# ScalarE's rounding of the second and third image's taps, moved from behind its first rounding of an image to behind the second level's last exponential

## The chip, the cores and the metric

The kernel runs on the 8 cores of one Trainium2 chip. Each core computes one of the eight images (128 channels, 24 x 24 points) by itself; no core waits for another. The time is that of the slowest core, in microseconds (us).

## The reference, cut to what matters

Four layers follow each other. The first two are not touched. The third ("level 2" in the names) and the heart of the fourth ("level 3") are:

```python
# level 2: attention over the 576 points, then the residual
q, k, v = Wq @ x2 + bq, Wk @ x2 + bk, Wv @ x2 + bv        # 16, 16, 128 channels
x3 = alpha[0] * (v @ softmax(q.T @ k, axis=-1).T) + x2
# level 3: two 3x3 convolutions of x3, an attention on each, a 3x3 convolution of both results
xs = relu(bn(conv3x3(x3, w_sam)))
sam = gamma_sam * (v3 @ softmax(q3.T @ k3, axis=-1).T) + xs   # q3, k3, v3 from xs
xc = relu(bn(conv3x3(x3, w_cam)))
cam = gamma_cam * (softmax(xc @ xc.T / 24) @ xc) + xc
out = conv3x3(concat(sam, cam), w_out)
```

## The kernel before, in words

**The convolutions.** TensorE multiplies in a format with fewer bits (`F32R`), so a product of two fp32 arrays is made as three: high x high (`hh`), low weight x high image (`lh`) and high weight x low image (`hl`), where high is the array rounded and low is the array minus its high part. The convolution with `w_sam` (`conv 0`, function `direct`, 54 matmuls in `ps_C`, line L1386) takes the nine taps as they are, once for rows 12 to 23 of the image and once for rows 0 to 11. The other three convolutions (`w_cam` on x3, `w_out` on sam and on cam) are done along the rows in a transformed form (Winograd, function `winograd`, line L1409): from each image of x3, sam and cam (`n` = 0, 1, 2, the first, second and third image) come four half-width images, `wino_in[n][i]`, by one addition or subtraction each (line L477, on VectorE or GpSimd); from each of the three sets of taps come four sets `wino_h[:, n, i]` with their low parts `wino_l[:, n, i]`.

**Who prepares the taps.** Sets 0 and 3 of an image are taps as they are: ScalarE rounds them (`round_taps(n)`, L670, two instructions for an image, only waiting for the DMA of the taps). Sets 1 and 2 are sums: GpSimd makes them (`wino_middle(n)`, five instructions, L598 to L602). The four low parts are subtractions on GpSimd (`wino_lows(n)`, L611), which wait for ScalarE's two rounded sets of that image (`wino_out_hi[n]`).

**The order.** Every engine runs its queue strictly in the order of the program. Two strings of steps written by hand, `FOUR_HEADS` and `LATE`, set the order of the attention and convolution steps for TensorE, VectorE and ScalarE; a step's letter is the PSUM bank pair it uses. GpSimd has an order of its own, written out in its block: `wino_middle(0)`, `wino_lows(0)`, `wino_middle(1)`, `wino_lows(1)`, `wino_inputs(0)` (two of the four transformed images of x3: `wino_in[0][1]` and `wino_in[0][0]`), `wino_middle(2)`, `wino_lows(2)`, and then two transformed images each of sam and of cam.

**The part of `LATE` around the change:** `... pv1 2 0 2 D, conv 0 42, qk 3 0 A, conv 0 12, conv 1 8, qk 3 1 B, vT1 3 0 D, conv 1 10, max1 3 0 A, es1 3 0, max1 3 1 B, ...`. `st1 2 ...` are the score products of level 2, whose exponentials ScalarE takes (`exps1`, L765); `pv1 2 ...` are the products with the values (TensorE, L1475), after which VectorE writes x3 as high, full and low (`attended`, L1033 and L1037) and two transformed images (L477); `qk 3` are the queries and keys of level 3 from xs, in two parts; ScalarE rounds them (`qk_high`, L740) and VectorE writes them with their low parts into `q_stack1` and `k_stack1` (`stack`, L985); `max1 3 0` is the first score product of level 3 for the maxima (TensorE), which waits for both parts; VectorE takes the maxima (L994), ScalarE the exponentials for the sums (L748). Between these steps ScalarE rounds the transformed images of x3 (`round_inputs(0, ...)`, L793), VectorE subtracts to get their low parts (L1055), and ScalarE takes the batch norms with the relu (`relu(0, part)`, L776). In the trace one name stands for all that shares a buffer: `q_stack`, `k_stack` and `probs` hold level 3's arrays and the transformed images too, `x_h`, `x_f`, `x_l` are x3's high, full and low parts. Products that go through the small helper `one` have its line, L1156.

Of the kernel before, what the change touches and what calls it, by code (L numbers as in the profile page):

```python
# [230 lines left out]
def program(nc, x, weights, conv_w, out):  # L231
    with ExitStack() as ctx:
# [23 lines left out]
        def wait_full(eng, use, part=None):  # L256

            t = uses[use]
            eng.wait_ge(t.full, t.filled_before + (t.fills if part is None else part))
            return t  # L260
# [9 lines left out]
        def w(name):  # L270
            at, rows, cols = COLS[name]
            return wts[0:rows, at:at + cols]
# [140 lines left out]
        def query_half(g):  # L413

            first, last = CHUNKS[LATE_CHUNKS[g][0]], CHUNKS[LATE_CHUNKS[g][-1]]
            return slice(first[0], sum(last))

        def key_pair(i):

            return [j for j in (2 * i, 2 * i + 1) if j < NC]  # L420
# [8 lines left out]
        def of_level(kind, *of):  # L429

            return [s for s in late_order if s[0] == kind and s[1:1 + len(of)] == of]
# [13 lines left out]
        def ends_half(step):  # L445

            return step[0] == "pv1" and of_level(*step[:3])[-1] == step

        def halves_done(step):

            last = [of_level("pv1", step[1], g)[-1] for g in range(2)]
            return sorted(last, key=late_order.index).index(of_level(*step[:3])[-1]) + 1
# [19 lines left out]
        def wino_taps(n, kx):  # L472
            return conv_f[:, 1 + n].rearrange("p (y x) o -> p y x o", y=KSIZE)[:, :, kx, :]
# [163 lines left out]
        def _(act):  # L637
# [28 lines left out]
            def round_taps(n):  # L666

                act.wait_ge(conv_loaded[1 + n], 16)
                for i, kx in ((0, 0), (3, 2)):
                    s.activation(wino_h[:, n, i], wino_taps(n, kx), ACT.Copy).then_inc(wino_out_hi[n], 1)  # L670
# [39 lines left out]
            def values(t, dst, scale=1.0):  # L710

                s.activation(dst[:, 0:NC - 1, 0:C], t.flat[:, 0:(NC - 1) * C].rearrange("p (c o) -> p c o", o=C),
                             ACT.Copy if scale == 1.0 else ACT.Identity, scale=scale if scale == 1.0 else scale[0:128])\
                    .then_inc(t.drained, 1)
                s.activation(dst[0:TAIL, NC - 1, 0:C], t.flat[0:TAIL, (NC - 1) * C:NC * C],
                             ACT.Copy if scale == 1.0 else ACT.Identity, scale=scale if scale == 1.0 else scale[0:TAIL])\
                    .then_inc(t.drained, 1)
# [18 lines left out]
            def qk_high(n, p):  # L736

                at, wide = pieces[n][p]
                t = wait_full(act, ("qk", n, p))
                s.activation(qkh[:, at:at + wide], t.flat[:, 0:wide], ACT.Identity,  # L740
                             scale=w("lo_rows") if n == 2 else lo_rows3[:],
                             bias=qk2_lo_b[:] if n == 2 else zero[:]).then_inc(hi_ready[n], 1)

            def sums1(n, c):
                rows = CHUNKS[c][1]
                t = wait_full(act, ("max1", n, c))
                act.wait_ge(nrm1_ready[n], of_level("max1", n).index(("max1", n, c)) + 1)
                s.activation(t.ap[0:rows, :, 0:NH], t.ap[0:rows, :, 0:NH], ACT.Exp, bias=nrm1[0:rows, c:c + 1],  # L748
                             accum_out=sum1[0:rows, c:c + 1])                    .then_inc(sum1_ready[n] if c in (last_sum(n, 0), last_sum(n, 1)) else t.drained, 1)

            def logs1(n, g):
                for c in LATE_CHUNKS[g]:
                    if c != last_sum(n, g):
                        wait_drained(act, ("max1", n, c))
                act.wait_ge(sum1_ready[n], of_level("ln1", n).index(("ln1", n, g)) + 1)
                act.wait_ge(stack1_set, STACK1_SET)
                of, log, _ = small_columns(n, g)
                s.activation(log, sum1[:, of], ACT.Ln).then_inc(log1_ready[n], 1)

            def exps1(n, g, i):  # L760
                of = key_pair(i)
                rows = CHUNKS[of[-1]][1]
                t = wait_full(act, ("st1", n, g, i))
                cols = query_half(g)
                s.activation(probs1[0:rows, of[0]:of[-1] + 1, cols], t.ap[0:rows, 0:len(of), 0:cols.stop - cols.start],  # L765
                             ACT.Exp).then_inc(t.drained, 1)

            def relu(which, part):

                if which == 0:  # L770
                    t = wait_full(act, ("conv", 0), part + 1)
                    src, dst, done = part_of(t, part), xs, t.drained
                else:
                    wait_drained(act, ("wino", 1, 0, 3), part + 2)
                    src, dst, done = points(y, part), xc, xc_ready
                s.activation(points(dst, part), src, ACT.Relu, bias=bn_off[:, which:which + 1],  # L776
                             scale=bn_inv[:, which:which + 1]).then_inc(done, 1)

            def copy_m2(which):
                t = wait_full(act, ("wino", which, 1, 2))  # L780
                s.activation(m2[:], t.ap[:, 1, 0:NH], ACT.Copy).then_inc(t.drained, 1)

            def channel_exps():
                t = wait_full(act, ("gram",))
                act.wait_ge(cbias_ready, 1)
                s.activation(cexp[:], t.flat[:, 0:C], ACT.Exp, bias=cbias[:], scale=N ** -0.5, accum_out=csum[:])\
                    .then_inc(t.drained, 1)

            def round_inputs(n, of=WINO[1:]):

                for i in of:
                    act.wait_ge(wino_in_whole[n][i], 1)
                    s.activation(wino_in_h[n][i], wino_in[n][:, i], ACT.Copy).then_inc(wino_in_hi[n][i], 1)  # L793
# [15 lines left out]
            done = [0] * 2  # L809
            for step in late_order:  # L810
                if step == ("vT1", 3, 1):
                    wait_full(act, ("pv1", 2))
                    values(wait_full(act, ("vT1", 3)), vT1, w("gamma3"))
                elif step[0] == "es1":
                    sums1(*step[1:])
                elif step[0] == "ln1":
                    logs1(*step[1:])
                elif step[0] == "st1":
                    exps1(*step[1:])
                elif step[0] == "relu1":  # L820
                    for part in range(len(PARTS)):
                        relu(1, part)
                elif step[0] == "qk":
                    qk_high(*step[1:])
                    round_inputs(0, WINO[2:3] if step[2] == 0 else WINO[3:])
                elif step[0] == "ycT":
                    values(wait_full(act, step), ycT)
                elif step[0] == "gram":
                    channel_exps()
                elif ends_half(step) and halves_done(step) == 2:  # L830
                    round_inputs(step[1] - 2, WINO[1:2])
                elif step[0] == "PcT":
                    t = wait_full(act, step)
                    s.activation(cprobT[:], t.flat[:, 0:C], ACT.Copy).then_inc(t.drained, 1)
                    round_inputs(1, WINO[2:])
                elif step[0] == "conv" and step[1] < 2:
                    which = step[1]
                    if not any(done):
                        for n in (1, 2):
                            round_taps(n)  # L840
                    before, done[which] = done[which], done[which] + step[2]
                    if which == 0:
                        for part in range(before // PRODUCTS, done[0] // PRODUCTS):
                            if part == 0:
                                act.wait_ge(bn_ready, 1)
                            relu(0, part)
                    elif before < WINO_HALF <= done[1]:
                        copy_m2(1)
# [303 lines left out]
        def _(pe):  # L1152
# [27 lines left out]
            for c, (_, rows) in enumerate(CHUNKS):  # L1180
                if c in (0, 3):
                    wait_drained(pe, ("x12T",), 1 if c == 0 else 2)
                ins = mm(t.ap[0:K0, 0, 0:M0], x12T[0:rows, c, 0:K0], x12T[0:rows, c, K0:], start=c == 0, stop=c == NC - 1)
# [377 lines left out]
```

## Time and profile before

| | |
|---|---|
| runs of the kernel | 117.81, 116.50 us; median 117.16 us |
| the profiled execution | 116.33 us |
| its span on the slowest core (core 2) | 114.5 us |
| spans of the eight cores | 111.5 to 114.5 us |
| mean granted TensorE clock | 0.952 (core 2) to 0.985 (cores 1 and 7) |
| busy on core 2 | PE 101.0 us, DVE 72.4, ACT 60.0, POOL 57.7 |

A span is from a core's first to its last instruction; the time of an execution lies 1.8 us over the span of its slowest core. PE is TensorE's matmuls, DVE VectorE, ACT ScalarE, POOL GpSimd. All times inside the kernel are us from the start of that core's span.

### The profile page before, as it was taken

What the parts mean: (1) busy time and instruction counts of PE and PEld (TensorE: products, weight loads), DVE (VectorE), ACT (ScalarE), POOL (GpSimd) and SP (SyncE); (2) the same over time, 40 slices, a digit from 0 to 9 for tenths busy, and PEclk for the clock granted to TensorE, in tenths of its full rate; (3) what the DMA queues carried; (4) which work ended last, traced back from release to release, by engine and by line L of the source; (5) the groups of instructions that cost most, each with busy time, mean ns of one, the idle gap of its engine ahead of it and who ended that gap; (6) DMA issues with size and microseconds to landing.
All of it is one profiled execution on the core that took longest, in us unless ns stands there. A gap on an engine that the chain in (4) does not pass through costs nothing.

```text
span 114.5 us, 1885 instructions; the slowest of 8 cores (111.5 to 114.5 us)
## 1 busy us (share of the span) xinstructions
PE 101.0 (88%) x630; PEld 74.3 (65%) x630; DVE 72.4 (63%) x169; ACT 60.0 (52%) x120; POOL 57.7 (50%) x60
## 2 busy tenths in 40 slices
PE   6985999799988999999589999959389799999990
PEld 2544655567866546567438799947369787779980
DVE  6572156799989834468977091069885621599951
ACT  4085244999988885024878108233185538251410
POOL 8970001199893158029999703999791000333300
PEclk9999599999999999999999999999955899999998
DMA  2598992044400000000000000000000000000002
GB/s 65 159 155 242 268 309 93 9 99 107 103 3 0 0 6 0 0 0 6 0 0 0 0 0 0 9 0 0 0 0 0 0 0 0 6 0 3 0 0 103
DMA packets 3225, 5.00 MB, mean 44 GB/s; under 512 B 1424, under 2 KB 2064, under 8 KB 3216
## 3 DMA queue, kind: packets, MB, share of 16 engines
q1 hardware_dynamic: 2928, 4.57, 15.3%
q10 hardware_dynamic: 288, 0.31, 1.0%
q8 instruction: 5, 0.08, 0.3%
q14 instruction: 4, 0.03, 0.1%
HBM read 3.70 MB, written 0.29 MB: 35 GB/s over the span
## 4 chain that ended last, share of the span: by engine, by line
PE 62%; DVE 12%; ACT 9%; issue 6%; POOL 5%; DMA 4%; ACTq 0%; DVEq 0%; POOLq 0%
PE ps_D L1475 8%; PE ps_A L1156 8%; PE ps_C L1409 7%; PE ps_C L1156 7%; PE ps_D L1156 6%; PE ps_B L1156 6%; PE ps_D L1409 4%; DMA wts<-weights 4%; POOL wino_l L611 3%; PE ps_C L1312 3%; PE ps_B L1312 2%; DVE k_stack L1055 2%; PE ps_D L1215 2%; PE ps_C L1330 1%; DVE nrm L994 1%
## 5 line engine op out<-in xcount | busy, mean ns | idle before, releaser
L793 ACT ACTIVATE q_stack<-probs 128x312 fp32r<-128x312 f32 x8 | 3.7, 463 | 15.5 <-DVE probs L477 12.9
L1475 PE MATMUL ps_D<-probs,vT 128*128 128x256 f32 (+1 forms) x40 | 11.2, 410 | 0.6 <-ACT probs L765 0.6
L1055 DVE TENSOR_TENSOR k_stack<-probs,q_stack 128x312 fp32r<-128x312 f32 x10 | 7.3, 746 | 6.5 <-POOL probs L477 6.2
L611 POOL TENSOR_TENSOR wino_l<-conv_f,wino_h 128x384 fp32r<-128x384 f32 x6 | 6.0, 1004 | 6.2 <-ACT wino_h L670 5.4
L1475 PEld LDWEIGHTS ps_D<-probs,vT 128*128 128x128 f32 x40 | 7.0, 189 | 2.6 <-ACT probs L765 1.0
L477 POOL TENSOR_TENSOR probs<-sam_f 128x312 f32<-128x312 f32 x2 | 2.0, 996 | 12.9 <-DVE sam_f L1040 12.9
L573 POOL TENSOR_TENSOR q_stack<-pair_sums,qk_parts 32x576 fp32r<-32x576 f32 x4 | 5.6, 1408 | 4.9 <-ACT pair_sums L702 4.6
L504 POOL TENSOR_TENSOR pair_sums<-probs 128x576 f32<-128x576 f32 x3 | 4.7, 1582 | 5.6 <-ACT probs L729 5.5
L601 POOL TENSOR_TENSOR wino_h<-pair_sums,conv_f 128x384 fp32r<-128x384 f32 x6 | 6.4, 1069 | 0.2
L602 POOL TENSOR_TENSOR pair_sums<-pair_sums,conv_f 128x384 f32<-128x384 f32 x6 | 6.3, 1046 | 0.0
L1156 PE MATMUL ps_A<-ones 128*128 128x512 bf16 x15 | 5.3, 518 | 1.0 <-DVE minus_half L865 1.0
L611 POOL TENSOR_TENSOR wino_l<-pair_sums,wino_h 128x384 fp32r<-128x384 f32 x6 | 5.9, 1010 | 0.0
L504 DVE TENSOR_TENSOR pair_sums<-probs 128x576 f32<-128x576 f32 x5 | 3.7, 776 | 3.3 <-ACT probs L729 3.3
L1409 PE MATMUL ps_C<-q_stack,wino_h 128*128 128x288 f32 x24 | 5.5, 345 | 0.2 <-ACT q_stack L793 0.2
L1156 PE MATMUL ps_A<-q_stack,k_stack 98*128 98x288 f32 (+4 forms) x20 | 5.4, 342 | 0.2 <-ACT probs L729 0.2
L1409 PE MATMUL ps_C<-k_stack,wino_h 128*128 128x288 f32 x21 | 4.6, 330 | 1.0 <-DVE k_stack L1055 1.0
L1409 PE MATMUL ps_C<-q_stack,wino_l 128*128 128x288 f32 x24 | 5.3, 329 | 0.0
L557 POOL TENSOR_TENSOR rstd<-var_eps,minus_half 128x1 f32<-128x1 f32 x1 | 0.6, 570 | 9.2 <-DVE var_eps L914 9.2
L729 ACT ACTIVATE probs<-ps_D 128x576 f32<-128x576 f32 x7 | 4.6, 651 | 0.9 <-PE ps_D L1156 0.8
L1409 PEld LDWEIGHTS ps_C<-q_stack,wino_h 128*128 128x128 f32 x24 | 4.2, 223 | 0.5 <-ACT q_stack L793 0.4
L953 DVE TENSOR_REDUCE nrm<-ps_C 128x1 fp32r<-128x576 f32 (+1 forms) x6 | 4.5, 746 | 0.1
L1409 PEld LDWEIGHTS ps_C<-k_stack,wino_h 128*128 128x128 f32 x21 | 3.6, 213 | 1.4 <-DVE k_stack L1055 1.2
(315 smaller groups left out, 291.9 us busy)
## 6 DMA issues: line engine op xcount, KB each, us to landing
conv_f<-conv_w SPq DMA_DIRECT2D x4, 576.0 KB, 10.8
k_stack<-qk_parts SPq DMA_DIRECT2D x12, 72.0 KB, 2.0
wts<-weights SPq DMA_DIRECT2D x1, 461.0 KB, 6.8
probs<-x SPq DMA_DIRECT2D x1, 288.0 KB, 3.4
out<-probs SPq DMA_DIRECT2D x2, 144.0 KB, 1.8
wts<-weights ACTq DMA_DIRECT2D x1, 208.5 KB, 4.8
wts<-weights SPq DMA_DIRECT2D x1, 128.0 KB, 2.5
wts<-weights SPq DMA_DIRECT2D x2, 64.0 KB, 3.3
```

The source lines that it names most:

```text
L504: engine.tensor_tensor(pair_sums[:, g, i, 2 * t:2 * t + 2, :], first, second, ALU.add)\
L573: g.tensor_tensor(q_stack[2 * HD:SH, h, :], q_full[own], q_hi[own].bitcast(F32), ALU.subtract)\
L601: g.tensor_tensor(wino_h[:, n, i], both, g1, op).then_inc(wino_mid_hi[n], 1)
L602: g.tensor_tensor(wino_f[n][:, i], both, g1, op).then_inc(wino_f_ready[n], 1)
L611: g.tensor_tensor(wino_l[:, n, i], whole, wino_h[:, n, i].bitcast(F32), ALU.subtract)\
L729: s.activation(probs[0:rows, j, 2 * two:2 * two + 2, g * NH:(g + 1) * NH], t.ap[0:rows, :, 0:NH], ACT.Exp, scale=HD ** -0.5).then_inc(t.dr ...
L953: v.tensor_reduce(nrm[0:rows, h, c:c + 1], t.ap[0:rows, :, 0:NH], AX.XY, ALU.max, negate=True)\
L1055: v.tensor_tensor(wino_in_l[n][i], wino_in[n][:, i], wino_in_h[n][i].bitcast(F32), ALU.subtract)\
L1156: return mm(ap, lhsT, rhs, start=True, stop=True)
L1312: ins = mm(t.ap[h * HD:(h + 1) * HD, 0, 0:NH], vT[:, j, h * HD:(h + 1) * HD], probs[:, j, h, g * NH:(g + 1) * NH], start=products[0] == (" ...
L1409: ins = mm(t.ap[:, use.index(i, 2) - 2, 0:NH], (wino_l if kind[0] == "l" else wino_h)[:, n, i, ky, :], (wino_in_l if kind[1] == "l" else w ...
L1475: ins = mm(y_cols(n, cols.start, cols.stop), vT1[:, j, :], probs1[:, j, cols], start=products[0] == ("pv1", n, g, j), stop=products[-1] == ...
```

## The change

In ScalarE's program the call of `round_taps(1)` and `round_taps(2)` (four instructions of one row of taps each) moves. It stood at the first `conv` step, that is, behind `round_inputs(0, WINO[1:2])`, which waits for a transformed image of x3. It now stands right behind the exponential of the last `st1 2` step (`st1 2 1 2`), ahead of that wait.

```diff
                 elif step[0] == "st1":
                     exps1(*step[1:])
+                    if step == of_level("st1", 2)[-1]:
+                        for n in (1, 2):
+                            round_taps(n)
...
                 elif step[0] == "conv" and step[1] < 2:
                     which = step[1]
-                    if not any(done):
-                        for n in (1, 2):
-                            round_taps(n)
                     before, done[which] = done[which], done[which] + step[2]
```

On ScalarE, between the last two exponentials of level 2 and the rounded keys of level 3, the order before is (L793 rounds `wino_in[0][2]`, the four L670 are the taps, L776 is the relu of the first part of `conv 0`, L740 `qk_high(3, 0)`):

```order
L765 ACTIVATE probs<-ps_C 128x2x320
L765 ACTIVATE probs<-ps_A 64x320
L793 ACTIVATE q_stack<-probs 128x312
L670 ACTIVATE wino_h<-conv_f 128x384 x4
L776 ACTIVATE probs<-ps_C,bn_off,bn_inv 128x288
L740 ACTIVATE qkh<-ps_A,zero,lo_rows 128x288
```

and now, with what each instruction waits for:

```order
L765 ACTIVATE probs<-ps_C 128x2x320 [waits C_full]
L765 ACTIVATE probs<-ps_A 64x320 [waits A_full]
L670 ACTIVATE wino_h<-conv_f 128x384 [waits conv_loaded2]
L670 ACTIVATE wino_h<-conv_f 128x384
L670 ACTIVATE wino_h<-conv_f 128x384 [waits conv_loaded3]
L670 ACTIVATE wino_h<-conv_f 128x384
L793 ACTIVATE q_stack<-probs 128x312 [waits wino_in_whole02]
L776 ACTIVATE probs<-ps_C,bn_off,bn_inv 128x288 [waits C_full,bn_ready]
L740 ACTIVATE qkh<-ps_A,zero,lo_rows 128x288 [waits A_full]
```

The four roundings have changed places with the wait for the transformed image; nothing else on ScalarE moves, and no other engine's queue changes. On GpSimd, whose first L611 below waits for two of the four roundings (`wino_out_hi1`), the order before and now is this one (`D_drained` is x3 written, `wino_in_lo03` the last low part of x3's transformed images):

```order
L602 TENSOR_TENSOR pair_sums<-pair_sums,conv_f 128x384
L611 TENSOR_TENSOR wino_l<-conv_f,wino_h 128x384 [waits wino_out_hi1,wino_f_ready1,wino_mid_hi1]
L611 TENSOR_TENSOR wino_l<-pair_sums,wino_h 128x384 x2
L611 TENSOR_TENSOR wino_l<-conv_f,wino_h 128x384
L477 TENSOR_TENSOR probs<-x_f 128x312 [waits D_drained]
L477 TENSOR_TENSOR probs<-x_f 128x312
L598 TENSOR_TENSOR pair_sums<-conv_f 128x384 [waits conv_loaded3]
L601 TENSOR_TENSOR wino_h<-pair_sums,conv_f 128x384 [waits wino_sum2]
L602 TENSOR_TENSOR pair_sums<-pair_sums,conv_f 128x384
L601 TENSOR_TENSOR wino_h<-pair_sums,conv_f 128x384
L602 TENSOR_TENSOR pair_sums<-pair_sums,conv_f 128x384
L611 TENSOR_TENSOR wino_l<-conv_f,wino_h 128x384 [waits wino_f_ready2,wino_out_hi2,wino_mid_hi2,wino_in_lo03]
```

None of these rows moved; the wait in the second is released by instructions that stand elsewhere now. On VectorE the order before and now is, from x3's last high part to the first maxima of level 3:

```order
L1033 SCALAR_TENSOR_TENSOR x_f<-ps_D,abv,x 128x11x24
L1037 TENSOR_TENSOR x_l<-x_f,x_h 128x11x24 [waits x3_hi,D_drained]
L477 TENSOR_TENSOR q_stack<-x_f 128x312 [waits D_drained]
L477 TENSOR_TENSOR probs<-x_f 128x312
L1055 TENSOR_TENSOR k_stack<-probs,q_stack 128x312 [waits wino_in_whole01,wino_in_hi01]
L1055 TENSOR_TENSOR k_stack<-probs,q_stack 128x312 [waits wino_in_whole02,wino_in_hi02]
L985 SCALAR_TENSOR_TENSOR q_stack<-ps_A,qkh 64x288 [waits qk3_hi_ready,A_full]
L985 SCALAR_TENSOR_TENSOR k_stack<-ps_A,qkh 64x288
L477 TENSOR_TENSOR probs<-x_f 128x312 [waits D_drained]
L1055 TENSOR_TENSOR k_stack<-probs,q_stack 128x312 [waits wino_in_whole00,wino_in_hi00]
L985 SCALAR_TENSOR_TENSOR k_stack<-ps_B,qkh 64x288 [waits qk3_hi_ready,B_full]
L985 SCALAR_TENSOR_TENSOR q_stack<-ps_B,qkh 64x288
```

Here too no row moved; `wino_in_whole01` and `wino_in_whole00` are GpSimd's two L477 above.

## Rows read from the trace of the kernel before

**Rows 1.** The page's first part: busy us and share of the span, core 2

```profile
PE 101.0 (88%) x630; PEld 74.3 (65%) x630; DVE 72.4 (63%) x169; ACT 60.0 (52%) x120; POOL 57.7 (50%) x60
```

**Rows 2.** The cores: span and mean granted clock of some

```profile
core 2: 114.5 us, clock 0.952
...
core 5: 112.9 us, clock 0.970
...
core 7: 111.5 us, clock 0.985
```

**Rows 3.** Chain that ended last, core 2, 66 to 84: start, length, what

```profile
68.81 0.40 DVE probs L477
...
69.23 0.46 ACT q_stack L793
69.70 0.84 ACT wino_h L670 x2
...
70.70 3.95 POOL wino_l L611 x4
74.65 1.38 POOL probs L477 x2
...
76.28 1.28 DVE k_stack L1055
```

**Rows 4.** ScalarE in order of time, core 2

```profile
62.93 0.43 ACT L765 ACTIVATE probs<-ps_A 64x320 f32<-64x320 f32 x1
...
69.61 1.75 ACT L670 ACTIVATE wino_h<-conv_f 128x384 fp32r<-128x384 f32 x4
71.26 0.57 ACT L776 ACTIVATE probs<-ps_C,bn_off,bn_inv 128x288 f32<-128x288 f32 x1
72.98 0.59 ACT L740 ACTIVATE qkh<-ps_A,zero,lo_rows 128x288 fp32r<-128x288 f32 x1 [1.14 <-PE ps_A L1156]
```

**Rows 5.** GpSimd in order of time, core 2

```profile
64.26 1.00 POOL L602 TENSOR_TENSOR pair_sums<-pair_sums,conv_f 128x384 f32<-128x384 f32 x1
70.70 1.02 POOL L611 TENSOR_TENSOR wino_l<-conv_f,wino_h 128x384 fp32r<-128x384 f32 x1 [5.44 <-ACT wino_h L670]
...
79.35 1.26 POOL L601 TENSOR_TENSOR wino_h<-pair_sums,conv_f 128x384 fp32r<-128x384 f32 x1
```

**Rows 6.** VectorE in order of time, core 2

```profile
65.63 0.54 DVE L1033 SCALAR_TENSOR_TENSOR x_h<-ps_D,abv,x 128x312 fp32r<-128x312 f32 x1 [3.22 <-PE ps_D L1475]
...
66.66 0.48 DVE L1037 TENSOR_TENSOR x_l<-x_f,x_h 128x312 fp32r<-128x312 f32 x1
...
77.48 0.44 DVE L985 SCALAR_TENSOR_TENSOR q_stack<-ps_A,qkh 64x288 fp32r<-64x288 f32 x1
...
79.66 1.29 DVE L1055 TENSOR_TENSOR k_stack<-probs,q_stack 128x312 fp32r<-128x312 f32 x1
...
81.84 0.47 DVE L1055 TENSOR_TENSOR k_stack<-probs,q_stack 128x312 fp32r<-128x312 f32 x1
...
99.55 1.01 DVE L477 TENSOR_TENSOR probs<-sam_f 128x312 f32<-128x312 f32 x1
```

**Rows 7.** TensorE in order of time, core 2

```profile
72.29 0.65 PE L1156 MATMUL ps_A<-probs,wts 128*128 128x288 f32 x2
...
76.41 0.53 PE L1409 MATMUL ps_C<-k_stack,wino_h 128*128 128x288 f32 x2 [0.97 <-DVE k_stack L1055]
77.14 0.72 PE L1156 MATMUL ps_B<-probs,wts 128*128 128x288 f32 x2 [0.21 <-ACT probs L776]
...
82.07 0.50 PE L1156 MATMUL ps_A<-k_stack,q_stack 96*128 96x288 f32 x2 [2.10 <-DVE q_stack L985]
```

**Rows 8.** TensorE, core 7, the first maxima product of level 3

```profile
80.48 0.50 PE L1156 MATMUL ps_A<-k_stack,q_stack 96*128 96x288 f32 x2 [2.09 <-DVE q_stack L985]
```

**Rows 9.** Windows of core 2, then of core 7: busy, PEclk (granted clock), DMA

```profile
84.00:88.00 4.00, 3.66 (x15) 3.56 (x16) 2.66 (x8) 3.10 (x10) 2.27 (x3) 0.50 0.00 0
...
84.00:88.00 4.00, 3.88 (x27) 3.36 (x25) 3.60 (x10) 3.12 (x10) 0.71 (x1) 0.94 0.00 0
```

## The prediction

> **What bounds the kernel now.** The page's first part comes first: TensorE's matmuls are busy for 101.0 of 114.5 us, nearly twice as long as ScalarE and GpSimd [rows 1]. So a gain has to be idle time of TensorE that goes, or a clock that comes back. TensorE in order of time shows where it idles late in the program: 0.97 us before the matmul at 76.41, 0.21 before 77.14, and 2.10 before the first maxima product of level 3 at 82.07 [rows 7]. The chain of waits, read backwards from there, tells why: VectorE's low parts at 76.28, behind GpSimd's two transformed images at 74.65 (1.38 us), behind GpSimd's four low parts of the second image's taps at 70.70 (3.95 us), behind two of ScalarE's roundings at 69.70 (0.84 us), behind the rounding of a transformed image at 69.23, which waits for VectorE's subtraction at 68.81 [rows 3]. The low parts of these taps aren't needed before the convolution of sam, near 100 us; they are on the chain only because the two transformed images stand behind them in GpSimd's queue.
>
> The engines' own rows confirm it. ScalarE's last exponential of level 2 starts at 62.93 and takes 0.43 us, so ScalarE is free at 63.36; the four roundings start at 69.61 [rows 4]. They wait for nothing but the DMA of the taps, which other instructions on GpSimd read long before. GpSimd ends its sums at 64.26 + 1.00 = 65.26 and idles 5.44 us until the roundings [rows 5].
>
> **ScalarE's side of the change.** Four roundings take 1.75 us in a row [rows 4]. Moved to 63.36 they end at 65.11, inside idle time of ScalarE that lasts until 69.23: the instruction behind them waits for VectorE's result at 68.81 + 0.40 [rows 3]. No work is added and nothing is queued behind them that could have run. Cost: nothing; if that cover were gone it would be at most 1.75 us. The first relu no longer has the roundings ahead of it. Before it started at 71.26, and TensorE took up the first queries-and-keys product at 72.29 [rows 4, 7], so by itself an earlier relu gives TensorE nothing.
>
> **GpSimd's side.** The second image's two roundings are done at about 63.36 + 0.88 = 64.2, before GpSimd's sums end. Its four low parts then start at 65.3, not 70.70: 5.4 us earlier. They last 3.95 us alone [rows 3], that is until 69.2. The two transformed images need x3 in full, which VectorE has some 0.8 us ahead of 68.81, at about 68.0 (its last low part and an L477 lie between). So they would start at 69.2 and not 74.65.
>
> **What is late next: VectorE beside GpSimd.** These 3.95 us now lie over VectorE's most urgent instructions, from x3's high part at 65.63 to the subtraction that ended at 69.21 [rows 6, 3]. A VectorE instruction with two arrays from SBUF is slow while GpSimd adds or subtracts: L1055 took 1.29 us at 79.66 and 0.47 at 81.84, the first while GpSimd's L601 ran, the second while it was idle; L477 took 1.01 beside GpSimd's shorter instruction at 99.55. GpSimd pays as well, 1.26 us at 79.35 for what takes 1.00 [rows 5, 6]. One with an array from PSUM and only one from SBUF doesn't suffer: L985 took 0.44 at 77.48 beside the same GpSimd code [rows 6]. Up to the first rounding VectorE has four of the former kind (L1037 twice, L477 twice) and four of the latter (L1033). Bounds: nothing if they miss GpSimd's instructions, and 4 x (1.29 - 0.48) = 3.2 us if each pays in full. GpSimd's instructions are shorter for the last two, and there is one GpSimd instruction or part of one for each, so I take 2.7 us: VectorE's second L477 ends at 71.9, not 69.2.
>
> The Trainium skill ("SBUF — State Buffer", section "Who interferes with whom") states it as an exclusive lock: a VectorE instruction with two SBUF inputs and a GpSimd instruction that reads SBUF shut each other out, whoever starts first, and one with at most one SBUF input is untouched. The rows of L1055, L477 and L985 agree with that. Read strictly, VectorE would wait for a whole GpSimd instruction (1.00) and then need its own 0.47, so 1.47 for each; four would cost 4.0 instead of 3.2 us and the gain would be about 0.5 us smaller than the sum below. The row has 1.29, and the measurement is used.
>
> **The new chain, with core 2's times.** ScalarE rounds at 71.9 to 72.4 and takes the relu until 73.0. TensorE reaches the product behind it at 72.3 and so waits some 0.7 us (bounds: 0 with no slowing, 1.2 with all of it). x3's first low part, needed by the third group of matmuls at 68.9, comes at 67.9 at worst, and needs no wait. Before, it worked from that product at 72.29 to the pause that ended at 76.41, that is until 75.44, 3.15 us for the product, 12 direct matmuls and six of `conv 1 8` [rows 7]; from 73.0 this gives 76.15. The last two of `conv 1 8` follow without the pause, since the low part they need is done at 73, and are issued in 0.27 (half of the 0.53): 76.4. The second relu (0.57) no longer stands behind a wait for GpSimd; the direct matmuls end near 75.3 (an estimate: two thirds of the 3.15 us), so it ends near 75.9 and isn't waited for. The second queries-and-keys product is at 76.4 instead of 77.14 and its rounding ends at 77.7 (0.69 + 0.59 behind, as at 72.29 and 72.98 [rows 4, 7]). Meanwhile VectorE does two low parts until 74.3, the first stack (two L985, 0.9) until 75.2, one L477 and one L1055 until 77.7 with GpSimd's sums of the third image beside them (1.25 each), and the second stack until 78.7. A maxima product could start at 78.8. TensorE's own queue takes longer: before, from the product at 77.14 to the beginning of the pause, 82.07 - 2.10 = 79.97, it was 2.8 us [rows 7], now from 76.4 until 79.2. So the maxima product starts at **79.1 to 79.2 instead of 82.07; I take 3.0 us**. With no slowing of VectorE TensorE's queue gives 72.3 + 3.15 + 0.27 + 2.8 = 78.5 (3.6 us); with the full one, 79.7 (2.4 us). These are the two ends.
>
> **The clock.** Core 2 has a granted clock of 0.50 from 84 to 88, core 7 has 0.94 there [rows 9]; on both the clock fell to 1.2 GHz soon after the pause of 2.1 us. From the start of the maxima product to the end of the span core 2 needs 114.5 - 82.07 = 32.4 us, core 7 needs 111.5 - 80.48 = 31.0 [rows 2, 7, 8]. The longer stretch at 1.2 GHz costs 1.4 us. The short one costs nothing visible, since the exponentials and maxima lead there. The change takes away 3.3 us of pauses (0.97 + 0.21 + 2.10 [rows 7]) and adds one of 0.7 and, between the first maxima products, some that TensorE's half clock filled before. I expect the long stretch to go: **1.4 us**. The bounds are 0 and 1.4.
>
> **Sum.** 3.0 + 1.4 = 4.4 us; core 2's span goes from 114.5 to 110.1. Core 5, whose span is 112.9 without the long stretch, goes to 109.9, so core 2 or one like it stays the slowest. The profiled execution took 116.33 and would take 111.9; the median of the two runs shown is 0.8 above that execution, and against it I predict 117.16 - 4.4 = **112.8 us**. Spread between executions (116.50 to 117.81) adds 0.7 either way: 111.3 to 114.1 with the two ends.
>
> **Rivals.**
>
> The clock stays down. The pauses that are left or new (0.7 us ahead of the product at 73, the ones between the maxima products) still let one core of eight fall to 1.2 GHz for long. For it: the metric takes the worst of eight cores, and core 2 is already late by 1.6 us at the maxima product against core 7 [rows 7, 8]. Then only 3.0 us are gained: 114.2, 113.5 to 115.0.
>
> The contention eats more. Were GpSimd's sums of the third image and VectorE's low parts to slow each other throughout, so that the stack ends 1.5 us later than in my sum, 1.5 us is gained and the clock isn't: 115.7. Against it: VectorE's L985 isn't slowed, and GpSimd's five sums end before 78.
>
> Slower. The place is VectorE's L1033, four instructions that make x3 high and full. L1033 reads PSUM, one SBUF array and one column of scalars from SBUF; if the scalars count as a second input, these four are slowed too, 0.8 us each, 3.2 more, and the first one delays TensorE's convolution directly. ScalarE's relu then ends near 76.5, TensorE stands still for 4 us, the stack ends near 82.5, and the long pause brings the low clock back twice: 117.2 + 0.4 + 1.4 = 119. It decides from the point where VectorE's work up to the second L477 takes over 6 us longer than now. Against it speaks L985's 0.44; its form with a scalar column isn't in the overlap.
>
> It doesn't do what it says. GpSimd's first low part also waits for its own sums and might be held by something the trace puts down to ScalarE; then 117.2. Against it: it started right behind the second rounding [rows 3, 5].
>
> Better than forecast. VectorE is slowed little, and no core comes late to the maxima product as core 2 did by 82.07 - 80.48 = 1.6 us: then the slowest span is near core 7's 111.5 - 3.6 = 107.9 and the time, with spread, 110 to 111.
>
> **How the numbers follow.** Forecast 0.57, clock stays down 0.23, better than forecast 0.06, contention eats more 0.07, no effect 0.03, slower 0.04. The range leaves out no effect, slower and most of contention: 110.8 to 115.0. About 2% (2.3 us, so 114.8) is what a measurement of this kernel tells from no change. Below it lie forecast, better and most of clock stays down: 0.85. Within it contention, no effect and the rest: 0.11. Slower 0.04.
>
> **What would show it.** On ScalarE, the four L670 right behind the last L765 and idle time behind them; on GpSimd, L611 at 65.3 with no idle time ahead and L477 near 69.7; on VectorE, L1037 and L477 of 0.9 to 1.3 us where they took 0.48, L1033 still 0.54, and no long idle time before the first L1055; on TensorE, a new wait of under 1.2 us before the product at 73, none before `conv 1`'s low-image matmuls, a pause of under 0.7 us before the first maxima product (core 2: near 79), and no long stretch at a clock of 0.50 behind it. The prediction is wrong if VectorE's L1033 is slowed, if the wait at 73 is over 2 us, or if that stretch stays.

## The result and the profile after

| | before | after |
|---|---|---|
| median of all executions | 116.76 us (10: 115.64 to 120.82) | 111.45 us (11: 110.38 to 114.23) |
| ratio | | 0.956, interval 0.951 to 0.961 |
| spans of the eight cores, profiled execution | 111.5 to 114.5 us | 107.0 to 109.7 us |
| granted clock | 0.952 to 0.985 | 0.984 to 1.000 |

The ratio compares undisturbed executions only, so it isn't quite the quotient of the medians. The forecast was 4.4 us less than a median of 117.16 us, that is 112.8 us in a range of 110.8 to 115.0; 4.4% is 5.1 us, and the changed kernel's median is 111.45 us. The changed kernel was timed twice more beside other kernels: 0.960 (0.953 to 0.967) and 0.958 (0.950 to 0.966).

ScalarE in order of time after the change, core 2 (the core that [rows 4] show):

```profile
62.91 0.43 ACT L765 ACTIVATE probs<-ps_A 64x320 f32<-64x320 f32 x1
63.24 1.75 ACT L670 ACTIVATE wino_h<-conv_f 128x384 fp32r<-128x384 f32 x4
71.77 0.47 ACT L793 ACTIVATE q_stack<-probs 128x312 fp32r<-128x312 f32 x1 [6.77 <-DVE probs L477]
72.14 0.57 ACT L776 ACTIVATE probs<-ps_C,bn_off,bn_inv 128x288 f32<-128x288 f32 x1
73.62 0.59 ACT L740 ACTIVATE qkh<-ps_A,zero,lo_rows 128x288 fp32r<-128x288 f32 x1 [0.91 <-PE ps_A L1156]
```

The four roundings stand directly behind the last exponential, in the same 1.75 us, with 6.77 us of idle time behind them. GpSimd on the same core, against [rows 5]:

```profile
64.27 1.00 POOL L602 TENSOR_TENSOR pair_sums<-pair_sums,conv_f 128x384 f32<-128x384 f32 x1
65.40 1.00 POOL L611 TENSOR_TENSOR wino_l<-conv_f,wino_h 128x384 fp32r<-128x384 f32 x1
66.35 2.25 POOL L611 TENSOR_TENSOR wino_l<-pair_sums,wino_h 128x384 fp32r<-128x384 f32 x2
68.56 1.01 POOL L611 TENSOR_TENSOR wino_l<-conv_f,wino_h 128x384 fp32r<-128x384 f32 x1
69.53 1.86 POOL L477 TENSOR_TENSOR probs<-x_f 128x312 f32<-128x312 f32 x2
```

The idle 5.44 us are gone; the transformed images come at 69.53 and not 74.61. What that costs VectorE stands in its rows, against [rows 6]:

```profile
65.61 0.54 DVE L1033 SCALAR_TENSOR_TENSOR x_h<-ps_D,abv,x 128x312 fp32r<-128x312 f32 x1 [3.21 <-PE ps_D L1475]
66.07 0.54 DVE L1033 SCALAR_TENSOR_TENSOR x_f<-ps_D,abv,x 128x312 f32<-128x312 f32 x1
66.64 1.08 DVE L1037 TENSOR_TENSOR x_l<-x_f,x_h 128x312 fp32r<-128x312 f32 x1
...
68.56 1.31 DVE L1037 TENSOR_TENSOR x_l<-x_f,x_h 128x264 fp32r<-128x264 f32 x1
69.79 1.01 DVE L477 TENSOR_TENSOR q_stack<-x_f 128x312 fp32r<-128x312 f32 x1
70.72 1.01 DVE L477 TENSOR_TENSOR probs<-x_f 128x312 f32<-128x312 f32 x1
71.66 2.51 DVE L1055 TENSOR_TENSOR k_stack<-probs,q_stack 128x312 fp32r<-128x312 f32 x2
```

L1033 keeps its 0.54 us with GpSimd at work beside it; L1037 and L477, 0.43 to 0.48 before, take 1.01 to 1.31. VectorE has its second L477 done 2.5 us later than before, but no longer waits for GpSimd behind it. TensorE, against [rows 7]:

```profile
72.86 0.72 PE L1156 MATMUL ps_A<-probs,wts 128*128 128x288 f32 x2 [0.43 <-ACT probs L776]
...
75.94 0.43 PE L1409 MATMUL ps_C<-k_stack,wino_h 128*128 128x288 f32 x2
76.20 0.65 PE L1156 MATMUL ps_B<-probs,wts 128*128 128x288 f32 x2
...
78.79 0.42 PE L1156 MATMUL ps_A<-k_stack,q_stack 96*128 96x288 f32 x2
...
80.99 0.53 PE L1156 MATMUL ps_A<-k_stack,q_stack 96*128 96x288 f32 x2 [0.84 <-ACT ps_A L748]
```

The three pauses of 0.97, 0.21 and 2.10 us are gone, one of 0.43 is new, and the maxima product starts at 78.79 instead of 82.07. Behind it TensorE waits 0.84 us for ScalarE's exponentials, where it had waited 0.55 us before. The windows of the changed kernel's core 2 from 80 to 84 and from 82 to 86 (PE busy, granted clock, DMA):

```profile
80.00:84.00 4.00, 2.89 (x20) 1.00 0.00 0
82.00:86.00 4.00, 3.73 (x26) 1.00 0.00 0
```

In [rows 9] this core had a granted clock of 0.50 from 84 to 88; the two windows here cover the same distance behind the maxima product.

**A measure that is steadier than the time.** Cores come to this place 63 to 67 us into their span, differently in each execution. So each trace was cut in two: the *front*, from VectorE's first L1033 (x3's first high part) to the start of the first maxima product of level 3, and the *tail* from there to the end of the span. Worked out from rows like the ones above, for all eight cores of each profiled execution:

| kernel | front | tail | cores with a stretch of 1.2 GHz within 10 us of the maxima product | ratio of the times |
|---|---|---|---|---|
| before | 16.42 to 16.44 | 31.0 to 32.8 | 8 | 1 |
| after | 13.15 to 13.20 | 30.8 to 31.1 | 0 | 0.956 |
| only the second image's taps early | 13.88 to 13.99 | 30.8 to 31.1 | 0 | 0.961 |
| only the third image's taps early | 16.42 to 16.45 | 32.2 to 33.0 | 8 | 1.000 |
| before, GpSimd's transformed images first | 13.33 to 13.36 | 30.8 to 30.9 | 0 | 0.969 |
| before, TensorE kept busy in the pause | 16.44 to 16.45 | 30.9 to 31.2 | 0 | 0.990 |
| after, GpSimd's transformed images first | 12.59 to 12.60 | 30.9 to 31.2 | 0 | 0.958 |
| the same, GpSimd's later work held back | 12.49 to 12.51 | 30.8 to 31.2 | 0 | 0.952, 0.954 |
| after, third image's taps behind the relu | 13.02 to 13.19 | 30.8 to 31.2 | 0 | 0.955 |
| held back, all taps behind the relu | 12.50 to 12.51 | 30.8 to 31.1 | 0 | 0.953 |

The change takes 16.43 - 13.17 = 3.3 us from the front, and, core by core, between nothing (core 1) and 2.0 us (core 6) from the tail, depending on how long a core's clock was down before.

### The profile page after: what moved, and what is told of

The parts are those of the page before. It is cut to its first block and busy times, and to the rows that moved or that the text cites. A ratio compares the mean times of both kernels' runs of the same rounds, so it can differ in the third digit from the quotient of the medians.

```text
span 109.7 us, 1885 instructions; the slowest of 8 cores (107.0 to 109.7 us)
## 1 busy us (share of the span) xinstructions
PE 98.3 (90%) x630; PEld 71.7 (65%) x630; DVE 74.8 (68%) x169; ACT 59.9 (55%) x120; POOL 58.4 (53%) x60
## 5 line engine op out<-in xcount | busy, mean ns | idle before, releaser
L793 ACT ACTIVATE q_stack<-probs 128x312 fp32r<-128x312 f32 x8 | 3.7, 460 | 12.6 <-DVE probs L477 12.5
L477 POOL TENSOR_TENSOR probs<-sam_f 128x312 f32<-128x312 f32 x2 | 2.0, 995 | 11.4 <-DVE sam_f L1040 11.4
L611 POOL TENSOR_TENSOR wino_l<-conv_f,wino_h 128x384 fp32r<-128x384 f32 x6 | 6.0, 1001 | 2.1 <-DVE k_stack L1055 1.8
L611 POOL TENSOR_TENSOR wino_l<-pair_sums,wino_h 128x384 fp32r<-128x384 f32 x6 | 6.2, 1051 | 0.0
L1409 PE MATMUL ps_C<-q_stack,wino_h 128*128 128x288 f32 x24 | 4.8, 310 | 0.2 <-ACT q_stack L793 0.2
L1409 PE MATMUL ps_C<-q_stack,wino_l 128*128 128x288 f32 x24 | 4.6, 295 | 0.0
L1156 PE MATMUL ps_D<-q_stack,k_stack 98*128 98x288 f32 (+1 forms) x18 | 4.2, 315 | 0.3 <-DVE q_stack L1010 0.3
L1156 PEld LDWEIGHTS ps_A<-ones 128*128 128x128 bf16 x15 | 1.8, 124 | 3.6 <-issue 1.9
L729 ACT ACTIVATE probs<-ps_A 128x576 f32<-128x576 f32 (+1 forms) x6 | 3.9, 647 | 0.5 <-PE ps_A L1156 0.2
```

What stands on the lines that cost most here:

```text
L611: g.tensor_tensor(wino_l[:, n, i], whole, wino_h[:, n, i].bitcast(F32), ALU.subtract)\
L729: s.activation(probs[0:rows, j, 2 * two:2 * two + 2, g * NH:(g + 1) * NH], t.ap[0:rows, :, 0:NH], ACT.Exp, scale=HD ** -0.5).then_inc(t.dr ...
L1156: return mm(ap, lhsT, rhs, start=True, stop=True)
L1409: ins = mm(t.ap[:, use.index(i, 2) - 2, 0:NH], (wino_l if kind[0] == "l" else wino_h)[:, n, i, ky, :], (wino_in_l if kind[1] == "l" else w ...
```

## The experiments

**Which pair of taps does it.** First, only `round_taps(1)` at the early place, `round_taps(2)` back at the old one:

```diff
                     if step == of_level("st1", 2)[-1]:
-                        for n in (1, 2):
-                            round_taps(n)
+                        round_taps(1)
...
                     which = step[1]
+                    if not any(done):
+                        round_taps(2)
```

> Only the second image's taps (round_taps(1)) are rounded behind level 2's last exponential; the third image's stay behind the first rounding of a transformed image. My theory: the whole front gain comes from GpSimd's first low part of the second image's taps starting at 65 instead of 70, so this kernel does what the full change does: 0.956 of the kernel before (0.950 to 0.962), the maxima product of level 3 some 13.2 us behind VectorE's first high part of x3 (16.4 before). Rival, that ScalarE's own order counts (relu and roundings behind 1.75 us of taps): two of four roundings are still ahead of the relu, so only half or less of the gain, 0.975 to 0.98.

Measured: ratio 0.961 (0.952 to 0.971), median 111.05 us; front 13.95. GpSimd behaved as expected, but 0.8 us of the front were missing. GpSimd, ScalarE and then TensorE of this kernel, in order of time (x3's first high part starts at 63.95 on this core):

```profile
63.65 1.00 POOL L611 TENSOR_TENSOR wino_l<-conv_f,wino_h 128x384 fp32r<-128x384 f32 x1
...
70.01 0.46 ACT L793 ACTIVATE q_stack<-probs 128x312 fp32r<-128x312 f32 x1 [7.50 <-DVE probs L477]
70.38 0.92 ACT L670 ACTIVATE wino_h<-conv_f 128x384 fp32r<-128x384 f32 x2
71.21 0.57 ACT L776 ACTIVATE probs<-ps_C,bn_off,bn_inv 128x288 f32<-128x288 f32 x1
...
71.93 0.72 PE L1157 MATMUL ps_A<-probs,wts 128*128 128x288 f32 x2 [1.15 <-ACT probs L776]
```

The two roundings left in place (0.83 us until the relu starts) now stand between VectorE's late L477 and the relu that TensorE waits for, 1.15 us instead of 0.43. So my theory, that the front gain comes from GpSimd alone, fell in part: the rest comes from ScalarE's own order. The time doesn't show this, since the intervals of this ratio and of the full change's overlap; the front does, which is 0.7 to 0.8 us longer on every core.

**The other half.** `round_taps(2)` early and `round_taps(1)` at the old place (the same diff with the numbers changed).

> Only the third image's taps (round_taps(2)) are rounded early; the second image's stay behind the rounding of the transformed image. My theory: GpSimd still waits until some 70.1 (0.9 us less than before at most, since the second image's pair keeps its place directly behind the wait: nothing at all), so 1.00 of the kernel before (0.99 to 1.005), with the long idle time before GpSimd's L611 still there. Rival (ScalarE's order): 0.975 to 0.98, like the other half.

Measured: ratio 1.000 (0.995 to 1.006), median 116.30 us; front 16.43, as before. GpSimd, ScalarE and TensorE of this kernel, on a core that reaches x3's first high part 0.05 us earlier than in [rows 6]:

```profile
64.25 0.98 POOL L602 TENSOR_TENSOR pair_sums<-pair_sums,conv_f 128x384 f32<-128x384 f32 x1
70.65 1.02 POOL L611 TENSOR_TENSOR wino_l<-conv_f,wino_h 128x384 fp32r<-128x384 f32 x1 [5.42 <-ACT wino_h L670]
...
70.40 0.59 ACT L776 ACTIVATE probs<-ps_C,bn_off,bn_inv 128x288 f32<-128x288 f32 x1
...
72.25 0.65 PE L1157 MATMUL ps_A<-probs,wts 128*128 128x288 f32 x2
```

GpSimd still idles 5.42 us, so nothing is gained; here the relu came 0.8 us earlier too (70.40 for 71.26), and TensorE had no use for it (72.25 for 72.29). The two halves don't add up: 2.5 us of front for one, 0 for the other, 3.3 for both. The earlier relu is worth something only once GpSimd's work beside it has made VectorE late.

**The queue behind the roundings.** In the kernel before, with ScalarE untouched, GpSimd's program changes places:

```diff
             wino_middle(1)
-            wino_lows(1)
             wino_inputs(0)
+            wino_lows(1)
             wino_middle(2)
```

> ScalarE as in the kernel before (taps behind the wait), but GpSimd makes its two transformed images of x3 ahead of the low parts of the second image's taps. My theory: the low parts were on the chain only because the transformed images stood behind them in GpSimd's queue, so this gives the whole gain without touching ScalarE, and VectorE's x_l and L477 are hardly slowed: the maxima product 12.9 us behind VectorE's first high part of x3 (TensorE's own queue), ratio 0.950 (0.943 to 0.958). Rival (the gain needs ScalarE free of the four roundings): 0.985 to 1.0.

Measured: median 112.25 us, ratio 0.969 (0.960 to 0.979), above the expected 0.943 to 0.958. The front is 13.35, 0.45 more than expected. The tail, 30.8 to 30.9, is that of the changed kernel, and the program is unchanged up to x3's first high part; in this profiled execution several cores came there late, the slowest at 66.91. That points to a start that was late by chance in these four executions as the rest of the higher ratio; it isn't shown for the other three. GpSimd, VectorE and TensorE of this kernel, in order of time:

```profile
69.30 1.91 POOL L477 TENSOR_TENSOR probs<-x_f 128x312 f32<-128x312 f32 x2 [2.74 <-DVE x_f L1033]
73.05 1.01 POOL L611 TENSOR_TENSOR wino_l<-conv_f,wino_h 128x384 fp32r<-128x384 f32 x1 [1.84 <-ACT wino_h L670]
...
67.94 0.48 DVE L1037 TENSOR_TENSOR x_l<-x_f,x_h 128x312 fp32r<-128x312 f32 x1
...
70.54 1.01 DVE L477 TENSOR_TENSOR probs<-x_f 128x312 f32<-128x312 f32 x1
...
74.33 0.72 PE L1156 MATMUL ps_A<-probs,wts 128*128 128x288 f32 x2 [0.59 <-ACT probs L776]
```

GpSimd still waits for ScalarE (1.84 us), and it costs nothing any more, since nothing urgent is queued behind. 3.1 of the 3.3 us are there without touching ScalarE. What is missing has two parts: VectorE's L1037 is undisturbed, as expected, but its two L477 take 1.01 us each beside GpSimd's, and the four roundings again stand ahead of the relu, for which TensorE waits 0.59 us. With the same order on GpSimd and the roundings early (a later run) the front is 12.60, so the roundings' place is worth 0.75 us here.

**The clock by itself.** The kernel before with eight matmuls on constants in TensorE's pause, into the bank that the maxima product overwrites:

```diff
                 t = take(pe, ("max1", n, c))
                 if ("max1", n, c) == of_level("max1", n)[0]:
+                    if n == 3:
+                        warm(t.ap[:, 0], 8)
                     pe.wait_ge(stack1_set, STACK1_SET)
```

> The kernel before with eight matmuls on constants (128 x 512, into the bank that the maxima product overwrites) in TensorE's pause ahead of level 3's first maxima product. The chain of waits is untouched and the pause stays as long; only TensorE is kept busy in it. My theory: 1.2 to 1.6 us of the change's gain is the clock that comes back, so the stretch at a clock of 0.50 between 82 and 88 shrinks or goes and the slowest core gains 1.4 us: ratio 0.988 (0.983 to 0.993). Rival, that the whole gain is the shorter chain and the clock only follows: 1.00.

Measured: ratio 0.990 (0.984 to 0.996), median 114.87 us; front 16.44, unchanged; tail 30.9 to 31.2. TensorE of its core 1 in order of time, and that core's windows:

```profile
79.32 1.90 PE L1156 MATMUL ps_A<-ones 128*128 128x512 bf16 x8
81.60 0.50 PE L1156 MATMUL ps_A<-k_stack,q_stack 96*128 96x288 f32 x2 [0.38 <-DVE q_stack L985]
...
82.00:85.00 3.00, 2.16 (x15) 1.70 (x13) 2.71 (x5) 2.01 (x5) 3.00 (x4) 1.00 0.00 0
85.00:88.00 3.00, 2.73 (x22) 2.54 (x20) 2.41 (x7) 2.25 (x8) 0.81 (x1) 1.00 0.00 0
```

With the pause cut from 2.1 to 0.38 us of idle time the clock stays at 2.4 GHz on all eight cores. So the clock alone is worth 1.0% of the time or 1.2 us (0.5 to 1.8 by the interval), near the 1.4 us of the sum, with the chain of waits as long as before.

**What VectorE pays beside GpSimd.** The changed kernel with the same exchange in GpSimd's program as above:

> The changed kernel with GpSimd's two transformed images of x3 ahead of the low parts of the second image's taps. My theory: GpSimd is idle while VectorE makes x3, so L1037 takes 0.48 again and not 1.07 and 1.30, VectorE's second L477 ends 1 to 1.5 us earlier, and TensorE's wait of 0.40 us ahead of the first queries-and-keys product goes; the maxima product is bound by TensorE's queue. 0.3 to 0.4 us less than the changed kernel: ratio 0.953. Rival, that VectorE's later contention with GpSimd (now the low parts and the sums, nine instructions) holds the stack back instead: no gain or 0.5 us lost, 0.956 to 0.961.

Measured: ratio 0.958 (0.952 to 0.963), median 110.75 us, beside 111.38 us of the changed kernel on the same chip; front 12.60, 0.57 less. The time can't tell 0.6 us in so few executions, the front can. VectorE and TensorE of this kernel, on a core whose first high part of x3 starts at 65.23:

```profile
66.26 0.48 DVE L1037 TENSOR_TENSOR x_l<-x_f,x_h 128x312 fp32r<-128x312 f32 x1
...
68.88 1.01 DVE L477 TENSOR_TENSOR probs<-x_f 128x312 f32<-128x312 f32 x1
...
71.90 0.65 PE L1156 MATMUL ps_A<-probs,wts 128*128 128x288 f32 x2
```

L1037 took 0.48 and 0.43 us again, the two L477 still 1.01 to 1.02, and TensorE's wait for the relu was gone.

Then all that GpSimd does later was held back until VectorE's last low part of x3's transformed images:

```diff
             wino_middle(1)
-            wino_lows(1)
             wino_inputs(0)
-            wino_middle(2)
             pool.wait_ge(wino_in_lo[0][WINO[-1]], 1)
+            wino_lows(1)
+            wino_middle(2)
             wino_lows(2)
```

> As the run before this one, but GpSimd also waits with the low parts of the second image's taps and all work on the third image's until VectorE's last low part of x3's transformed images. My theory: VectorE is undisturbed until the maxima product, but TensorE's queue binds, so this equals the run before: 0.953, with VectorE idle before its stacks; the low parts are done by about 91, ahead of their use at 95. Rival (contention on VectorE is what still binds in the changed kernel): another 0.5 us or more, 0.948. If the later GpSimd work comes too late for sam's transformed images it loses 0.5 us or more.

Measured: ratio 0.952 (0.945 to 0.959), median 109.98 us; front 12.50. VectorE and TensorE of this kernel:

```profile
68.70 1.09 DVE L1055 TENSOR_TENSOR k_stack<-probs,q_stack 128x312 fp32r<-128x312 f32 x2
72.18 0.45 DVE L985 SCALAR_TENSOR_TENSOR q_stack<-ps_A,qkh 64x288 fp32r<-64x288 f32 x1 [2.39 <-ACT qkh L740]
...
76.63 0.42 PE L1156 MATMUL ps_A<-k_stack,q_stack 96*128 96x288 f32 x2
```

VectorE now idles before its stacks (2.39 us), and the front got only 0.1 us shorter: TensorE's own queue binds. The last low part on GpSimd ends at 89.7, ahead of its transformed images of sam at 92.1. Run again beside the changed kernel:

> The changed kernel once more, beside the best one: 0.957 of the kernel before.

> The changed kernel with GpSimd's transformed images first and all its later work behind VectorE's last low part, once more, to see whether the 0.66 us that its front is shorter shows in the time: 0.951, with the maxima product again 12.5 us behind x3's first high part. If the spread of the slowest core hides it, both are within 0.3% of each other.

Measured: 110.44 us, ratio 0.954 (0.948 to 0.961), against 111.03 us, 0.958 (0.950 to 0.966). Over both sessions the executions that the ratios compare have medians of 110.4 us (twelve, 109.2 to 110.7) and 111.0 us (ten, 109.9 to 111.5). The difference has the size of the shorter front, but the intervals of the ratios overlap: a gain over the changed kernel is likely, not shown by the times.

**The missing 0.8 us.** `round_taps(1)` early, `round_taps(2)` behind the relu of the convolution's first part:

```diff
-                        for n in (1, 2):
-                            round_taps(n)
+                        round_taps(1)
...
                             relu(0, part)
+                            if part == 0:
+                                round_taps(2)
```

> The second image's taps are rounded behind level 2's last exponential, the third image's behind the relu of the convolution's first part. My theory, after the run in which the third image's stayed ahead of that relu lost 0.8 us of the front: those two roundings were on the path only because they stood between the rounding of the transformed image and the relu that TensorE waits for. Behind it they lie in 0.91 us of ScalarE's idle time: maxima product 13.15 to 13.25 us behind x3's first high part, ratio 0.957. Rival (GpSimd's later order or something else about the third image's taps costs the 0.8): 13.9 to 14.0 again.

Measured: ratio 0.955 (0.947 to 0.963), median 110.60 us; front 13.02 to 13.19, that of the changed kernel. ScalarE of this kernel:

```profile
70.09 0.47 ACT L793 ACTIVATE q_stack<-probs 128x312 fp32r<-128x312 f32 x1 [7.57 <-DVE probs L477]
70.46 0.57 ACT L776 ACTIVATE probs<-ps_C,bn_off,bn_inv 128x288 f32<-128x288 f32 x1
70.93 0.92 ACT L670 ACTIVATE wino_h<-conv_f 128x384 fp32r<-128x384 f32 x2
71.94 0.59 ACT L740 ACTIVATE qkh<-ps_A,zero,lo_rows 128x288 fp32r<-128x288 f32 x1
```

The two roundings fill what had been 0.91 us of idle time. It was their place ahead of the relu that cost.

**Is the early place needed?** GpSimd held back as above, and all four roundings behind that relu:

> GpSimd's order as in the best kernel so far (transformed images first, everything else behind VectorE's last low part), and ScalarE rounds all four sets of taps behind the relu of the convolution's first part, as late as in the kernel before. My theory: with GpSimd's order set right the early place of the roundings is worth nothing by itself; 1.75 us of roundings just fit the 1.72 us that ScalarE idles there: 12.5 to 12.6 us from x3's first high part to the maxima product, ratio 0.950 to 0.953. Rival (the early place is needed): 13 us or more, 0.957 or above.

Measured: ratio 0.953 (0.946 to 0.960), median 110.41 us; front 12.50 to 12.51. With the two transformed images first in GpSimd's queue, the roundings may come as late as before the change, so long as they aren't ahead of the relu.

## Why the prediction was right

**What bounds the kernel** was read rightly. The low parts of the second image's taps were on the chain only because the transformed images stood behind them: letting these go first, with ScalarE untouched, gave 3.1 of the 3.3 us, and the third image's taps alone gave nothing.

**ScalarE's side: no cost, and an earlier relu worth nothing.** The first half held (6.77 us idle behind the roundings). The second half holds only for the kernel before, from which it was argued: there TensorE reached the product after the relu had ended, and the third image's taps alone, with the relu 0.8 us earlier, gave nothing. In the changed kernel it fails. VectorE is 2.5 us late, the relu sets when TensorE goes on, and one pair of roundings ahead of it costs 0.8 us of front. The sum came out without this because it followed the chain with all four roundings already away; whoever took from the text that ScalarE's own order is worth nothing would have been misled, as my first expectation was.

**VectorE beside GpSimd.** 2.7 us later was forecast, 2.5 came: two L1037 at 1.08 and 1.31, two L477 at 1.01. That four instructions would pay was right; the 2.7 between bounds of 0 and 3.2 was a choice. L1033, the mechanism of the rival "slower", is untouched. The Trainium skill's rule ("SBUF — State Buffer", "Who interferes with whom") put the border where the rows have it: 0.54 us for L1033, with one array from SBUF, and 1.01 to 1.31 us for those with two. Its exclusive lock also fits that the smaller L1037 (264 columns, 1.31 us) took longer than the larger one (312 columns, 1.08 us): it began together with a GpSimd instruction at 68.56 and ended 0.3 us behind that one's end. It needed 1.31 us, where the strict reading gives 1.44 (1.01 and its own 0.43). That doesn't decide against the lock: VectorE's instructions overlap a little when nothing disturbs them (before the change this L1037 of 0.43 us starts at 67.98 and the next at 68.33). The prediction's price of the strict reading was too low, though: four times 1.00 instead of 2.7 us would have made the gain 1.3 us smaller, not 0.5.

**The new wait** of TensorE was sized at 0.7 us and was 0.43; the second stack was expected until 78.7 and its last L985 ended at 78.54; and TensorE's queue, from which 79.1 to 79.2 was taken, was through at 78.79. So the front gained 3.3 us and not 3.0, between the two ends of 2.4 and 3.6. The difference is made up along TensorE's queue: the first queries-and-keys product started at 72.86 and not 73.0, the second was 3.34 us behind it and not 3.4, and from there to the maxima product it was 2.59 us and not 2.8. The last term was read from the kernel before, 77.14 to 79.97, and is the largest of the three misses.

**The clock** was put at 1.4 us for core 2, whose tail went from 32.4 to 30.8: 1.6. Over the slowest of eight cores, kept busy in the pause and nothing else, it was 1.0% or 1.2 us. The 1.6 lies above the upper bound of 1.4: that bound took core 7's tail of 31.0 us, with a short stretch at 1.2 GHz, as what core 2 could reach, and it reached 30.8. The rival that the clock stays down on some core didn't come true: the pauses that replaced the 2.1 us, on core 2 0.43 ahead and 0.84, 0.27 and 0.65 behind, left it at 2.4 GHz there on every core in the three profiled executions of the changed kernel. With only the second image's taps early even a pause of 1.15 us left it so.

**Sum.** On core 2, 3.3 + 1.6 = 4.9 us, its span from 114.5 to 109.6, against 4.4 and 110.1 forecast. Both terms were too small, by 0.3 and 0.2 us, and did not cancel. The median came out 1.35 us below the 112.8 forecast: 0.5 is the larger gain, and 0.4 is that two executions gave a median of 117.16 us before the change where ten gave 116.76; the remaining 0.45 us stays open. (The lower of the two ends in the prediction's sum is 117.16 - 5.0 - 0.7 = 111.5, not 111.3; the range from 110.8 doesn't depend on it.)

## What to carry to other kernels

When an engine's queue mixes work that is urgent with work that isn't, look first at what stands behind the wait, not only at what releases it: reordering the waiting queue or releasing it earlier took nearly the same off the front here, 3.1 and 3.3 us, and both together 3.8. An instruction that costs nothing where it stands must be judged again in the changed kernel, because a delay elsewhere can put it on the path. And a pause of TensorE costs more than its length where the clock falls behind it, so work that removes such a pause, or fills it, has a second gain.

## What the runs showed of the hardware

- In the kernel before, TensorE's clock fell to 1.2 GHz on all eight cores behind pauses of 0.97, 0.21 and 2.10 us (core 2's), from the start of the first maxima product, give or take 0.1 us, to 1.3 us behind it. On five of them it stayed down so long that the tail was 1.3 to 1.8 us longer than on cores 1 and 7. Eight matmuls on constants in the longest pause, 1.90 us of them, kept it at 2.4 GHz on all eight, though the maxima product came no earlier.
- The front is the same to 0.1 us on all cores and in repeated executions (13.13 to 13.20 in three of the changed kernel), while the spans differ by 3.0 us (106.7 to 109.7): the spread of the time arises before, in when a core reaches the place (62.7 to 65.7 us), not in the part that was changed.
- GpSimd pays for VectorE's instructions too: its two L611 took 2.25 us where they take 1.97 alone, and L598 took 1.25 instead of 1.00.
